# Normalising the attention value sums on VectorE, straight from PSUM

## The edit

DVE multiplies bank 4 with the spread reciprocals and writes `OT`; ACT's copy and POOL's product are gone. The reciprocal moves one slot earlier, the spreading too, and the product follows the spreading in the same slot. TensorE's waits for the copy become waits for the product.

```diff
-            def scaled(n):
-                pool.wait_ge(o_copied, n + 1)
-                pool.wait_ge(s_spread, n + 1)
-                pool.tensor_tensor(OT[:, n, :], OT[:, n, :], RA[:, :], ALU.mult).then_inc(o_scaled, 1)
...
-                n = due(slot, EVAC_AT + 3)
-                if n is not None:
-                    scaled(n)
...
-            def copied(n):
-                act.wait_ge(c_done, n + 1)
-                act.activation(OT[:, n, :], bank(4), ACT.Copy).then_inc(o_copied, 1)
...
-                n = due(slot, EVAC_AT)
-                if n is not None:
-                    copied(n)
...
+            def normalised(n):
+                dve.wait_ge(s_spread, n + 1)
+                dve.tensor_tensor(OT[:, n, :], bank(4), RA[:, :], ALU.mult).then_inc(o_scaled, 1)
...
-                for at, stage in ((0, sums_T), (1, sums_inverse), (2, sums_spread)):
+                for at, stage in ((0, sums_T), (0, sums_inverse), (1, sums_spread), (1, normalised)):
...
-                    wait(pe, o_copied, n)
+                    wait(pe, o_scaled, n)
                     wait(pe, s_T, n)
...
-                        pe.wait_ge(o_copied, QUADS)
+                        pe.wait_ge(o_scaled, QUADS)
```

More of the change, by code:

```diff
@@ L317, in block_kernel @@
         c_done = sem("c_done")
-        o_copied = sem("o_copied")
         s_T = sem("s_T")
```

## The program it belongs to

```python
scores = jnp.where(mask, scores * (1.0 / np.sqrt(L)), -jnp.inf)
w = jax.nn.softmax(scores, axis=-1)
v = jnp.einsum('bhsl,hld->bhsd', c, Wuv)
oh = jnp.einsum('bhst,bhtd->bhsd', w, v)
...
x = x + _layernorm(attention, axis=-1)
```

## The kernel as it stood

| what | before |
|---|---|
| time of the profiled execution | 709.95 us |
| its span | 708.2 us |
| PE busy | 655.8 us (93%) |
| DVE busy | 362.9 us (51%) |
| ACT busy | 305.1 us (43%) |
| POOL busy | 320.8 us (45%) |
| PE busy from 132 to 149 us (attention) | 15.81 of 17 us |
| DVE busy from 132 to 149 us | 13.21 of 17 us |

### One profiled run, no edit

How to read it: one execution, slowest core, us unless ns; L and a number is a source line. 1 busy time by engine, 2 the same in 40 slices (tenths; PEclk the granted TensorE clock), 3 DMA queues, 4 the chain that set the end, 5 groups by cost and what they waited for, 6 DMA issues and landing times.

```text
span 708.2 us, 12402 instructions
## 1 busy us (share of the span) xinstructions
PE 655.8 (93%) x4042; PEld 328.5 (46%) x4042; DVE 362.9 (51%) x748; ACT 305.1 (43%) x480; POOL 320.8 (45%) x436
## 2 busy tenths in 40 slices
PE   7787889989999999898989999999999999999995
PEld 6664555545554444443434444444444444444442
DVE  3876877677777887766463552322133221322222
ACT  2464566566655555566343351243203331043311
POOL 5595677776674554554253442233222332133321
PEclk9999999999999999999999999999999999999998
DMA  9244544322333223351141100100000000000001
GB/s 217 61 120 119 137 105 119 94 76 76 92 107 77 82 78 94 111 172 52 31 108 43 29 0 16 45 0 0 0 22 38 0 0 0 30 30 0 0 15 44
DMA packets 55628, 43.20 MB, mean 61 GB/s; under 512 B 31201, under 2 KB 45601, under 8 KB 55585
## 3 DMA queue, kind: packets, MB, share of 16 engines
q1 hardware_dynamic: 51072, 36.19, 18.8%
q0 software_dynamic: 3232, 6.29, 3.1%
q10 hardware_dynamic: 1280, 0.16, 0.2%
HBM read 26.77 MB, written 12.71 MB: 56 GB/s over the span
## 4 chain that ended last, share of the span: by engine, by line
PE 77%; DVE 11%; ACT 4%; issue 3%; DMA 2%; POOL 2%; SPq 1%; DVEq 0%; ACTq 0%; POOLq 0%
PE PS L1264 31%; PE PS L1290 16%; PE PS L1231 9%; PE PS L1243 7%; DVE rowmax L908 4%; PE PS L1186 3%; PE PS L1113 3%; PE PS L1204 2%; PE PS L1255 1%; ACT REG_P L667 1%; PE PS L1097 1%; PE PS L1188 1%; DMA REG_P<-in_L_attn_Wuk 1%; ACT REG_W L627 1%; DVE REG_W L1005 1%
## 5 line engine op out<-in xcount | busy, mean ns | idle before, releaser
L1264 PE MATMUL PS<-OT,REG_W 128*128 (+1 forms) x1024 | 227.6, 381 | 0.0
L1264 PEld LDWEIGHTS PS<-OT,REG_W 128*128 (+1 forms) x1024 | 100.3, 98 | 126.5 <-issue 12.6
L667 ACT ACTIVATE REG_P<-PS,kscale 128x512 f32<-128x512 f32 x160 | 107.4, 690 | 93.2 <-PE PS L1204 56.3
L908 DVE TENSOR_REDUCE rowmax<-PS 128x1 f32<-128x512 f32 (+3 forms) x176 | 108.4, 631 | 54.0 <-PE PS L1188 53.8
L556 POOL TENSOR_TENSOR REG_P<-STK,REG_P 128x512 f32 (+1 forms) x64 | 74.0, 1156 | 128.4 <-ACT REG_P L698 128.4
L1012 DVE SCALAR_TENSOR_TENSOR STK<-PS,sup,STK 128x512 f32<-128x512 f32 x64 | 48.0, 750 | 120.4 <-PE PS L1264 112.9
L512 POOL TENSOR_SCALAR_AFFINE_SELECT REG_P<-REG_P 128x256 f32<-128x256 f32 (+1 forms) x160 | 60.3, 383 | 66.8 <-ACT REG_P L667 66.6
L698 ACT ACTIVATE REG_P<-STK 128x512 f32 (+1 forms) x64 | 40.2, 629 | 92.8 <-DVE STK L1012 92.8
L1186 PE MATMUL PS<-STK 96*128 96x512 f16 (+3 forms) x256 | 64.1, 302 | 10.0 <-DVE rowmax L908 8.7
L1243 PE MATMUL PS<-WoT,OT 128*128 128x512 f32 x128 | 64.8, 601 | 1.2 <-DVE REG_W L853 0.8
L1290 PE MATMUL PS<-REG_P 128*128 128x512 f16 x256 | 57.9, 379 | 0.0
(11 more groups left out here) (154 smaller groups left out, 849.2 us busy)
## 6 DMA issues: line engine op xcount, KB each, us to landing
REG_W<-in_L_attn_x SPq DMA_DIRECT2D x32, 256.0 KB, 2.8
STK<-SX SPq DMA_DIRECT2D x48, 128.0 KB, 3.1
STK<-SK SPq DMA_DIRECT2D x48, 128.0 KB, 3.5
SX<-REG_W SPq DMA_DIRECT2D x16, 256.0 KB, 3.4
SK<-REG_W SPq DMA_DIRECT2D x16, 256.0 KB, 2.0
out_x<-WoT SPq DMA_DIRECT2D x16, 256.0 KB, 2.0
REG_W<-in_L_ffn_w_gate POOLq DMA_DIRECT2D x4, 512.0 KB, 3.5
REG_W<-in_L_ffn_w_up POOLq DMA_DIRECT2D x4, 512.0 KB, 3.5
```

Source lines behind the costliest of these rows:

```text
L667: act.activation(prob[:, n % 2, k, :], bank(2 + v % 2), ACT.Exp, scale=kscale[:, 2:3])\
L908: dve.tensor_reduce(rowmax[:, n % 2, heads[0]:heads[-1] + 1, s], PS[:, u % 2, 0:len(heads) * w].rearrange("p (i c) -> p i c", c=w), AX.X, ...
L1264: last = pe.matmul(bank(2 * m + u).rearrange("p (s t) -> p s t", t=P), w_gu[:, m, k, bass.ds(i * P, P)], x2T[:, bass.ds(c * GROUPS + k, 1) ...
```

## On the chip

New time over old: 1.0805, so slower.

The changed kernel takes 769.43 us (median of 4 runs, 766.66 to 770.63) against 711.86 us: the ratio is 1.0805, with an interval of 1.077 to 1.084. It is 57.6 us slower.

What follows compares the result with a forecast made beforehand. The prediction took TensorE's fixed-order work to bound attention, with the next weighted sums now held until DVE's product ends. It summed 712.2 + 33 - 4 = 741 us, range 725 to 753.

Steps and rivals of the forecast that it cites:

- Direction and place: Start of the next quad's weighted sums in attention: held until DVE's product ends; slower by over 0.2% given 0.93.
- nothing changes behind attention: The part of the kernel after attention: claimed to stay as it was, adding nothing to the forecast time.
- The wait of 2.2 us a quad, 33 us in all: Before TensorE's next weighted sums: start at about 163.6 instead of 161.43 us, paid by fifteen quads.
- DVE's chain: DVE from the first transpose's end to the product's end: 2.97 us, with small instructions some 3.2.
- the quad that stood for all fifteen: The one quad read: transpose from 159.75 to 160.42 us, weighted sums at 161.43; its 2.2 us delay applied to fifteen.
- Giving back 4 us: TensorE's waits for exponentials, 6.0 us in all: shortened without ACT's copy, though most vanish in the new wait.
- the sum: Whole kernel: 712.2 us plus 33 for the new waits, less 4 given back, makes 741 us.

## Review

### Why the prediction was wrong

The measured outcome is +57.6 us (711.86 to 769.43), and its main cause is the hold: TensorE may overwrite the PSUM bank of the value sums only when DVE has ended its product, which stands late in DVE's order. Fifteen waits for that product take 47.8 us in the trace. With the scalar engine's copy put back to free the bank, and all the rest of DVE's new work kept, the kernel took 729.04 us; with the whole DVE chain moved one slot earlier, and the bank still held until the product, it took 728.24 us. Either way some 40 us of the loss go.

- **Direction and place: right.** The prediction said that TensorE's in-order work bounds attention, that what ACT and POOL are relieved of does not decide when the weighted sums start, and that the product on DVE would. The kernel with a copy and a POOL product, in which TensorE only had to wait for DVE's spreading transpose, took 750.48 us, 32 us more than the same kernel without that wait. That nothing changes behind attention was right too: from the last weighted sums to the end the trace has 386.7 us before and 386.2 us after.
- **The wait of 2.2 us a quad, 33 us in all: too small.** It is 3.19 us on average, 47.8 us. DVE's chain was priced well: in the changed kernel the weighted sums start 2.43 to 4.26 us behind the end of DVE's first transpose, 3.3 us on average, and 3.2 were forecast. What was off is the quad that stood for all fifteen. In it TensorE, in the kernel before, had just waited 1.34 us for ACT, so that its weighted sums began 1.01 us behind the transpose; in eight of the 15 quads they began 0.15 us behind it. The same quad of the changed kernel, which still has that wait for ACT, waits 2.14 us for the product, as forecast; twelve of the others wait 2.90 to 4.24 us.
- **Giving back 4 us: too small.** The waits for exponentials fell from 6.0 to 1.3 us, about as forecast, but those for row maxima fell too, from 8.7 to 6.2 us, and 10 us of other waits vanished in all. A wait that vanishes just ahead of the new one makes the new one longer, so the two errors partly cancel: net idle time rose by 37.8 us, where 29 were forecast.
- **The step that failed: the sum held idle time alone.** It took TensorE's work to run as fast behind a wait as before. It did not: busy time rose by 21.8 us for the same 4042 matmuls. With idle time as measured and nothing else the sum would have given 750 us, still inside the range of 725 to 753; the busy time took the kernel out of it. The granted clock, 1.00 through attention before, was a mean of 0.84 to 0.92 in most of it; behind 13 of the 15 waits the 512-wide weighted sums ran, wholly or in part, at the lower of the two levels, 1.2 GHz in place of 2.4 (granted clock 0.50 from 159.27 to 163.30 us), with up to 1063 ns a matmul against 592. Filling each wait with three unused matmuls brought the clock back to 1.00 and the time to 748.83 us, 20.6 us less. With these 21.8 us the forecast of 741 would have been 763 us. The Trainium skill's page "TensorE: Matmul & The Clock Gate" (section "HAM oscillation — how this bites in real kernels") tells of a kernel that waits for a DMA in every tile and whose next tile starts at the low clock each time; the trace agrees for most quads, though behind some waits the sums began at the full clock and slowed only later, and behind two they did not slow at all.
- **Not named: DVE's order has a price of its own, hidden here by the hold.** Taking the reciprocal and the spreading one slot earlier, and nothing else, cost 5.7 us (718.53 us). Adding the product on DVE, with ACT's copy still freeing the bank, costs some 11.6 us more (729.04 us): it stands ahead of row maxima that the next scores need, and TensorE's waits for them, 8.7 us in the kernel before and 11.0 us with the earlier order, rise to 17.6 us. Those waits are a part of the two costs; where the rest arises is not shown. So neither version without the long wait is a gain.

Not settled is which waits bring the clock down: the runs show no clean order by their length (last section).

### What to carry to other kernels

Dropping a copy out of PSUM is not only a matter of which engine has time: ask who frees the bank, when in that engine's order, and how soon the next matmul into that bank is due. Read that start in several rounds before one is made to stand for all: here the round that was read had a wait of another kind just ahead of it. A cheap copy on an engine with slack can be worth keeping for that alone. When a change makes TensorE wait in every round, price the matmuls behind the wait at the lower clock as well; a quick test for it is to fill the wait with matmuls that nobody needs, sized by what such a matmul takes in the trace.

### What the runs showed of the hardware

- In the changed kernel eight 512-wide matmuls of the weighted sums take 1.06 us at the full clock and 1.94 us at the low one, and sixteen of them stand behind each wait for the product. Behind waits of 2.90 and 3.02 us they were slow from the first; behind those of 2.24 and 1.19 us all were fast. Behind one of 3.61 us the first eight took 1.06 us and the next eight 1.82 us, so that the clock fell only when TensorE was at work again; another wait of 3.61 us had slow ones from the first (1.93 us). In the kernel in which only a wait for the spreading transpose was added, sums were slow behind a wait of 1.83 us; of three waits of 2.29 us, two were followed by sums at the full clock throughout (1.07 and 1.07 us) and one by a second eight of 1.99 us. The length of the last wait alone does not settle it.

```profile
100.62 1.06 PE L1219 MATMUL PS<-REG_P,V 128*32 128x512 f32 x8 [2.24 <-DVE OT L929]
...
139.18 1.06 PE L1219 MATMUL PS<-REG_P,V 128*32 128x512 f32 x8 [3.61 <-DVE OT L929]
140.04 1.82 PE L1219 MATMUL PS<-REG_P,ones 128*32 128x512 f32 x8
...
199.62 1.94 PE L1219 MATMUL PS<-REG_P,V 128*32 128x512 f32 x8 [3.02 <-DVE OT L929]
```

- Read from PSUM or from SBUF, DVE's f32 product of 128x512 takes the same: a median of 692 ns in the changed kernel and 692 ns with the copy put back. The Trainium skill's page "VectorE: DVE Perf Modes" (section "Rules for kernel authors") says to accept the base speed for an elementwise operation on a matmul's output, or to copy it to SBUF first if many operations follow. For one operation the trace agrees that DVE wins nothing by the copy; here the copy's worth lay elsewhere, in the early release of the bank.
- An f32 matmul of 128x128 by 128x512 is two records of 592 ns that overlap, so that four of them took 3.67 us.
